# A gated long convolution and a ternary feed-forward of a decoder layer, run one after the other or merged into one stage

**Trace summary.** One profiled execution on the slowest core, in us unless ns is written; L12 is line 12 of the kernel. 1 busy time (PEld: TensorE's weight loads), 2 busy tenths in 40 slices (PEclk: granted clock), 3 DMA queues, 4 the chain that ended last, 5 costly groups with the idle time before them and its releaser, 6 DMA issues. The chain is left out here.

```text
span 1246.3 us, 21375 instructions
## 1 busy us (share of the span) xinstructions
PE 950.3 (76%) x6336; PEld 616.9 (49%) x6336; DVE 982.2 (79%) x1748; ACT 544.0 (44%) x1693; POOL 357.4 (29%) x485
## 2 busy tenths in 40 slices
PE   0485679897989797966548777777775499999996
PEld 0364456665666575744213332223332377777774
DVE  7655569897879788877649999999999586666664
ACT  0444577777777778776332222222221022222221
POOL 0000001010101011111128888888887111000011
PEclk9998889999999999977759999999999699999998
DMA  8237562433242424250012122111110501111100
GB/s 339 69 88 243 206 206 68 122 86 105 67 123 67 124 58 131 62 184 34 1 59 74 55 61 62 55 55 55 55 55 25 194 1 52 52 51 50 51 18 34
DMA packets 85115, 108.98 MB, mean 87 GB/s; under 512 B 9120, under 2 KB 70784, under 8 KB 83104
## 3 DMA queue, kind: packets, MB, share of 16 engines
q1 hardware_dynamic: 72640, 95.28, 25.1%
q10 hardware_dynamic: 12384, 12.58, 2.9%
HBM read 69.95 MB, written 21.10 MB: 73 GB/s over the span
## 5 line engine op out<-in xcount | busy, mean ns | idle before, releaser
L522 ACT ACTIVATE probs<-ps_s,neg_bias 128x256 f32<-128x256 f32 x512 | 236.0, 473 | 111.9 <-DVE neg_bias L628 76.4
L620 DVE TENSOR_REDUCE row_max<-ps_s 128x4 f32<-128x1024 f32 x128 | 156.3, 1221 | 82.9 <-PE ps_s L406 82.6
L794 PE MATMUL ps_conv<-prod_hi,toep 128*128 128x512 f16 x448 | 110.3, 387 | 86.9 <-DVE prod L885 48.0
L417 PE MATMUL ps_p<-x_hi,w_qkv 128*128 128x256 f16 x896 | 161.1, 278 | 17.4 <-DVE qk L640 17.4
L1087 PE MATMUL ps_h<-y_hi,ternary 128*128 128x256 f16 x704 | 159.9, 275 | 2.8 <-DVE y_lo L1244 2.8
L1087 PE MATMUL ps_h<-y_lo,ternary 128*128 128x256 f16 x704 | 159.8, 274 | 0.0
L588 POOL TENSOR_TENSOR o_lo<-o_whole,o_hi 128x256 f16<-128x256 f32 x32 | 21.9, 684 | 425.0 <-ACT o_hi L547 425.0
L825 ACT CAST prod_hi<-prod 128x1024 f16<-128x1024 f32 x32 | 33.5, 1047 | 242.9 <-DVE prod L885 229.8
L417 PE MATMUL ps_p<-x_lo,w_qkv 128*128 128x256 f16 x448 | 124.4, 278 | 0.0
L885 DVE TENSOR_TENSOR prod<-y1T,w_qkv 128x1024 f32 (+1 forms) x64 | 121.2, 1933 | 0.0
L794 PEld LDWEIGHTS ps_conv<-prod_hi,toep 128*128 128x128 f16 x448 | 40.0, 99 | 155.7 <-DVE prod L885 62.2
(11 more groups left out here) (150 smaller groups left out, 1984.1 us busy)
## 6 DMA issues: line engine op xcount, KB each, us to landing
stack<-qk SPq DMA_DIRECT2D x384, 64.0 KB, 2.0
w_chunk<-in_wffn SPq DMA_DIRECT2D x8, 1056.0 KB, 8.3
toeplitz<-filt_halves_dram ACTq DMA_DIRECT2D x8, 1024.0 KB
toep<-toeplitz SPq DMA_DIRECT2D x32, 256.0 KB, 2.6
w_part<-in_wffn SPq DMA_DIRECT2D x32, 176.0 KB, 2.4
x_stage<-in_xT SPq DMA_DIRECT2D x4, 1024.0 KB, 8.8
w_stage<-in_wproj SPq DMA_DIRECT2D x4, 1024.0 KB, 16.3
xT<-in_xT SPq DMA_DIRECT2D x8, 512.0 KB, 3.5
```

Source lines behind the costliest of these rows:

```text
L417: ins = pe.matmul(pair_sum(slot, now)[:, i, :], w4(w, w_at + i)[:, c, blk * P:blk * P + P], x[:, 1 - par, c * S:c * S + S], start=(c == 0 ...
L522: ins = act.activation(probs[:, slot % 4, w, s, :], ps_s[:, 2 * (slot % 2) + w, s, :], ACT.Exp, bias=neg_bias[:, slot % 2, w, s:s + 1], sc ...
L620: dve.tensor_reduce(row_max[:, hp], ps_s[:, 2 * hp:2 * hp + 2], AX, ALU.max).then_inc(max_done, 1)
L794: ins = pe.matmul(ps[:, par, lb, :], w, products[:, par, mb * B:mb * B + B].rearrange("p b i j -> p (b i j)"), start=all(x[0] != lb for x ...
```

**Old kernel.**

| | before |
|---|---|
| median time of 3 runs (lowest to highest) | 1250.95 us (1250.76 to 1252.59) |
| the profiled execution: time, span | 1248.07 us, 1246.3 us |
| mean granted TensorE clock | 0.941 of full speed |
| busy, all of the span: TensorE (PE) | 950.3 us, 76% |
| VectorE (DVE) | 982.2 us, 79% |
| ScalarE (ACT) | 544.0 us, 44% |
| GpSimd (POOL) | 357.4 us, 29% |

**Task.**

```python
def xattn(v, k, bias, x1, x2, num_heads):          # v: (B, D, L); k: (H, L), H = 32 filters; num_heads = 8
    vr, x1r, x2r = (t.reshape(B, H, 8, L) for t in (v, x1, x2))
    kv = vr[:, :, :, None, :] * x2r[:, :, None, :, :]                     # 8 x 8 products per filter
    y = irfft(rfft(kv, n=2 * L) * rfft(k, n=2 * L)[None, :, None, None, :], n=2 * L)[..., :L]   # causal convolution along L
    y = y + kv * bias.reshape(H, 8)[None, :, :, None, None]
    return jnp.einsum('bhijl,bhil->bhjl', y, x1r).reshape(B, D, L)        # gate by x1, sum over i

def ffn(x, w1, w3, w2):                                                   # weights rounded to -s, 0, +s; s = mean(abs(w))
    return (silu(x @ w1q.T) * (x @ w3q.T)) @ w2q.T                        # hidden width 1365

x = layernorm(x + attention(x, ...))                                      # x: (8, 256, 512), float32
x = layernorm(x + xattn(x, filters, bias, ctx, ctx, 8))                   # the 256 tokens are its D, the 512 channels its L
x = layernorm(x + ffn(x, w1, w3, w2))
```

**Patch.** Convolution and feed-forward become one stage. The operands of the convolution change places: the float16 halves of the products (one pair of batches, 2 x 64 columns) are stationary, and the Toeplitz rows of the filter move past them, so that PSUM holds 128 pairs by 512 channels; all four chunks go in float16 halves, and `toep_near` is gone. One unit is a filter and a pair of batches, 16 units are a period of four filters. VectorE gates a unit against rows of the context replicated by DMA, and TensorE adds the eight rows with a float32 matmul by a 0/1 matrix (`sum_gated`), straight into token order: after two filters `ps_r` holds 16 tokens of each of the 8 batches. The skip term is one more matmul per two filters. The 256 tokens of a period go through the feed-forward during the next period, one hidden chunk per unit from its sixth unit on. The code is unrolled, 10 periods of 16 slots in the order that `step` of each engine gives. `ternary` is prepared in 33 pieces in the first slots.

```diff
...
+TOEP_PARTS = 2 * FILTERS // TOEP_FILTERS
...
+                half, at = part % 2, part // 2 * TOEP_FILTERS
+                src = bass.AP(tensor=d["filt_halves"].tensor, offset=(half * FILTERS + at) * (D + P) + P,
+                              ap=[[D + P, TOEP_FILTERS], [-1, P], [1, D]])
+                dst = d["toeplitz"][at:at + TOEP_FILTERS, half]
...
+            ch.then(dve.tensor_tensor(t["conv_unscale"][:], unscale, t["unscale"][:, CK:CK + 1], ALU.mult))
...
+PAIRS_B = B // 2
+UNITS = FILTERS * PAIRS_B
+TOKENS = 2 * CH
+ROWS = FILTERS // 2
+TILE_UNITS = 4 * PAIRS_B
+TILES = FILTERS // 4
+GATED = 6
+TOEP_SLOTS = 3
...
+HID_AT, DOWN_LAG = 5, 2
+W_AT, U_AT, U_COPY_AT, Z_AT, Y1S_AT = (1, 9), (2, 10), (3, 11), (4, 12), (5, 13)
+RESID_AT, Y2_AT, Y2T_AT, Y2_HI_AT, Y2_LO_AT = (10, 2), (12, 4), (13, 5), (13, 5), (14, 5)
+SUM_AT, RESID3_AT, OUT_AT = 1, 2, 7
...
+def convolution_feed_forward(nc, t, d):
...
+        ps_c = ctx.enter_context(nc.psum_tensor("ps_c", [P, 2, D], F32))
+        ps_r = ctx.enter_context(nc.psum_tensor("ps_r", [P, D], F32))
+        ps_f = ctx.enter_context(nc.psum_tensor("ps_f", [P, D], F32))
+        ps_h = ctx.enter_context(nc.psum_tensor("ps_h", [P, 2, 2, S], F32))
+        ps_y = ctx.enter_context(nc.psum_tensor("ps_y", [P, 2, D], F32))
...
+        def slots(step):
+            for period in range(TILES + 2):
+                for u in range(TILE_UNITS):
+                    step(period, u, period * TILE_UNITS + u)
...
+            def load_rep(h):
+                wait(sp, gated_done, (h - 1) * PAIRS_B)
+                src = bass.AP(tensor=d["ctx_gate"].tensor, offset=h * 2 * CH * PAIRS_B * D,
+                              ap=[[PAIRS_B * D, 2 * CH], [0, CH], [1, PAIRS_B * D]])
+                sp.dma_start(rep[:, h % 2].rearrange("p b n -> p (b n)"), src).then_inc(rep_loaded[h % 2], 16)
...
+            def conv(n):
+                h, bp = n // PAIRS_B, n % PAIRS_B
+                if bp == 0:
+                    pe.wait_ge(toep_loaded[h % TOEP_SLOTS], 16 * (h // TOEP_SLOTS + 1))
+                    pe.wait_ge(lo_ready, 2 * h + 1)
+                wait(pe, gated_done, n - 1)
+                for mb in range(KC):
+                    if bp == 0 and mb == KC // 2:
+                        pe.wait_ge(lo_ready, 2 * h + 2)
+                    cols = slice(mb * B + 2 * bp, mb * B + 2 * bp + 2)
+                    for x, half in ((prod_hi, 0), (prod_hi, 1), (prod_lo, 0)):
+                        ins = pe.matmul(ps_c[:, n % 2, mb * P:D], x[:, h % 2, cols].rearrange("p b i j -> p (b i j)"),
+                                        toep[:, h % TOEP_SLOTS, half, 0:D - mb * P],
+                                        start=(mb == 0 and x is prod_hi and half == 0), stop=(mb == KC - 1 and x is prod_lo), skip_group_check=True)
+                ins.then_inc(conv_done, 1)
+            def sum_gated(h):
+                pe.wait_ge(gated_done, (h + 1) * PAIRS_B)
+                if h % 2 == 0:
+                    wait(pe, resid_done, h // 2)
+                for bp in range(PAIRS_B):
+                    n = h * PAIRS_B + bp
+                    ins = pe.matmul(ps_r[bp * 32:bp * 32 + 32, :], pick[:, h % 2, :], gated[:, n % GATED, :],
+                                    start=(h % 2 == 0), stop=(h % 2 == 1), skip_group_check=True)
+                ins.then_inc(sums_done, 1)
+            def skip_product(r):
...
+                pe.matmul(ps_f[:], skip_mix[:], gate_in[:], start=True, stop=True, skip_group_check=True).then_inc(u_done, 1)
+            def y2_transposes(r):
...
+            def hidden(k, c):
+                n = k * HC + c
+                if c == 0:
+                    pe.wait_ge(y2_lo_ready, 2 * k + 2)
+                if k == 0:
+                    pe.wait_ge(ternary_done, 3 * c + 2)
+                wait(pe, g_ready, n - 1)
+                for i in range(2):
                     for kc in range(KC):
                         for half, x in enumerate((y2_hi, y2_lo)):
...
+                            ins = pe.matmul(ps_h[:, n % 2, i, :], ternary[:, c, i, kc * P:kc * P + P], x[:, k % 2, kc, :],
                                             start=(kc == 0 and half == 0), stop=(kc == KC - 1 and half == 1), skip_group_check=True)
...
+            def down(k, c):
+                n = k * HC + c
+                pe.wait_ge(g_lo_ready, n + 1)
+                if k == 0:
+                    pe.wait_ge(ternary_done, 3 * c + 3)
                 if c == 0:
...
+                    wait(pe, resid3_done, 2 * k)
+                for s in range(2):
                     for half, x in enumerate((g_hi, g_lo)):
...
+                        ins = pe.matmul(ps_y[:, s, :], x[:, n % 4, s * P:s * P + P], ternary[:, c, 2, :],
...
+            def step(period, u, n):
+                if n < UNITS:
+                    conv(n)
+                if u % PAIRS_B == SUM_AT and 0 <= n // PAIRS_B - 1 < FILTERS:
+                    sum_gated(n // PAIRS_B - 1)
+                if n < UNITS and u in U_AT:
+                    skip_product(2 * period + U_AT.index(u))
+                if (r := row_half(Y2T_AT, period, u)) is not None:
+                    y2_transposes(r)
+                if (at := chunk_at(period, u, DOWN_LAG)) is not None:
+                    down(*at)
+                if (at := hidden_at(period, u)) is not None:
+                    hidden(*at)
...
+            def split(h, half):
+                act.wait_ge(prod_ready, 2 * h + half + 1)
+                wait(act, conv_done, (h - 1) * PAIRS_B)
+                at = slice(half * half_groups, (half + 1) * half_groups)
+                act.copy(prod_hi[:, h % 2, at], prod[:, at]).then_inc(hi_ready, 1)
...
+            def norm2(r):
+                pool.wait_ge(moments_done, r + 1)
+                s = r % 2
+                rsqrt(Chain(pool, rstd_chain, r * RSQRT_STEPS), pool, rstd[:, 0, s:s + 1], moments[:, 0, s, 1:2], [x[:, 0, s:s + 1] for x in nt])
...
+            def step(period, u, n):
+                if (r := row_half(RESID_AT, period, u)) is not None:
+                    norm2(r)
+                if u == RESID3_AT + 2 and period >= 2:
+                    norm3(period - 2)
+                if n < UNITS and u in W_AT:
+                    skip_input(2 * period + W_AT.index(u))
+                if n < UNITS and u in Z_AT:
+                    skip_gate(2 * period + Z_AT.index(u))
+                if n < UNITS and u in Y1S_AT:
+                    add_skip(2 * period + Y1S_AT.index(u))
+                if u % PAIRS_B < 2 and n // PAIRS_B + 1 < FILTERS:
+                    low(n // PAIRS_B + 1, u % PAIRS_B)
...
+            def product(h, half):
+                wait(dve, lo_ready, 2 * (h - 1) + half + 1)
+                at = slice(half * half_groups, (half + 1) * half_groups)
+                s = slice(h * CH, (h + 1) * CH)
+                dve.tensor_tensor(prod[:, at], y1T[:, at, s].unsqueeze(3).broadcast_to([P, half_groups, CH, CH]),
+                                  ctx_T[:, at, s].unsqueeze(2).broadcast_to([P, half_groups, CH, CH]), ALU.mult).then_inc(prod_ready, 1)
+            def gate(n):
+                h, bp = n // PAIRS_B, n % PAIRS_B
+                dve.wait_ge(conv_done, n + 1)
+                if bp == 0:
+                    dve.wait_ge(rep_loaded[h % 2], 16 * (h // 2 + 1))
+                if n >= GATED:
+                    dve.wait_ge(sums_done, (n - GATED) // PAIRS_B + 1)
+                dve.tensor_tensor(gated[:, n % GATED, :], ps_c[:, n % 2, :], rep[:, h % 2, bp, :], ALU.mult).then_inc(gated_done, 1)
...
+            def resid2_of(r):
+                k, s = r // 2, r % 2
+                dve.wait_ge(sums_done, 2 * r + 2)
+                dve.wait_ge(y1s_ready, r + 1)
+                wait(dve, y2T_done, r - 3)
+                wait(dve, stored, 32 * (k - 1))
+                dve.scalar_tensor_tensor(out=y2[:, k % 2, s, :], in0=ps_r[:], scalar=t["conv_unscale"][:, 0:1], in1=y1_rows[:, s, :],
+                                         op0=ALU.mult, op1=ALU.add).then_inc(resid_done, 1)
+                dve.wait_ge(resid_done, r + 1)
+                dve.bn_stats(stats[:, 0, s, :], y2[:, k % 2, s, :]).then_inc(stats_done, 1)
+                dve.wait_ge(stats_done, r + 1)
+                dve.bn_aggr(moments[:, 0, s, :], stats[:, 0, s, :]).then_inc(moments_done, 1)
+            def y2_of(r):
+                k, s = r // 2, r % 2
+                dve.wait_ge(rstd_chain, (r + 1) * RSQRT_STEPS)
+                dve.tensor_scalar(y2[:, k % 2, s, :], y2[:, k % 2, s, :], moments[:, 0, s, 0:1], rstd[:, 0, s:s + 1],
+                                  ALU.subtract, ALU.mult).then_inc(y2_ready, 1)
...
+            def step(period, u, n):
+                if 0 <= n - 1 < UNITS:
+                    gate(n - 1)
+                if (r := row_half(Y2_LO_AT, period, u)) is not None:
+                    y2_split(r)
+                if u % PAIRS_B < 2 and n // PAIRS_B + 1 < FILTERS:
```

(144 more changed lines are left out.)

572 lines of the change are left out of this document (153 added, 419 removed).

**Predicted.** TensorE was to bound the merged stage: 621 us start, 14 to the first convolution, 34 first period, 7 x 63.2 = 442, 8 + 30 last tokens, 14 tail, giving 1163; 5 us waits in 7 periods made 1198 us, range 1150 to 1245.

**Outcome.** Change in run time: +1.1%.

The changed kernel takes 1265.13 us (median of four runs, 1261.84 to 1267.42) where the kernel before takes 1250.86: a ratio of 1.0113, interval 1.0081 to 1.0145. It is slower, where 1198 us was forecast.

A forecast was written before the change was run, and what follows sets the result against it.

The forecast's parts named there:

- what bounds the middle: Full periods of the merged stage: TensorE the limit at 63.2 us, VectorE about 46 us, plus an estimated 5 us wait.
- the float32 products: Convolution in each period: 16 float32 sums and two skip products, 0.43 us each, 7.8 us on TensorE.
- the first period at 34 us: First period of the merged stage: TensorE's convolution units, float32 sums and skip products alone, 34 us.
- The way to a slower time that the forecast named: Each period: engines' orders don't overlap, VectorE's work delays TensorE, 7 x 21 us more, about 1345 us; slower had chance 0.13.
- the next period like the others: Second period: costed as one of seven full periods, 63.2 us each plus an estimated 5 us wait.
- the end at 52 us: After the last full period: the last tokens alone 8 + 30 us, then the tail of 14 us.
- the start: Entry to the merged stage: it begins at 621 us, with 14 us to the first convolution.

**Why the prediction was wrong.**

**The main cause.** The forecast was 1198 us, faster by 4%; the kernel took 1265 us, 1.1% slower. Two program orders at the ends of the merged stage, which the forecast did not cost, eat the gain. The first is the preparation of the ternary weights in the first two periods, 33 us: with 3 of 33 weight pieces prepared, these periods took 48.9 and 65.2 us instead of 68.3 and 79.1. The second is the down product ahead of the hidden products, about 15 us in the drain, where the last tokens pass through the feed-forward alone (75.5 us from the last unit to the end, 60.9 with the order turned round) and 1.3 us in each period between. With both orders mended the kernel took 1210.73 us, 0.9694 of the time before; that gave back 21 of the 33 us, and the 15 us.

**Right: what bounds the middle.** The forecast was that TensorE becomes the limit of the merged stage, with 63.2 us of work in a period and a wait of 5 us for the normalised rows. A period takes 66.3 us, with TensorE busy for 62.6 of them; VectorE, forecast at 46 us, is busy for 44.3. The 3.7 us of waits are four: 1.9 us are the normalised rows and their split, 1.5 us, not foreseen, are GpSimd's input to the skip product, and 0.3 us are the lower half of g, the gated hidden chunk.

**Right by luck: the float32 products.** Sixteen sums and two skip products of a period were priced at 7.8 us, 0.43 us each, from six rows of float32 matmuls in 2.74 us. Each of these products leaves two rows in the trace (six rows for a filter, where the kernel issues three), so one alone takes 0.86 us, and eighteen would be 15.4 us. But the sums run four side by side, 1.06 us for four, which the forecast did not count on either. The term measured 6.5 us of busy time.

**Wrong: the first period at 34 us.** That step counted TensorE's work alone. It took 68.3 us. 33 weight pieces, one in each slot, go from ScalarE to VectorE, and each engine's program order ties them to the convolution: ScalarE makes a mask behind the split of a product that VectorE has just made, and VectorE waits for that mask before it gates the next unit. When VectorE took each mask one slot later, its wait for masks in the first two periods fell from 40.5 to 15.1 us, the first period to 54.7 and the kernel to 1241 us. With three pieces left it was still 48.9 us, 15 over the forecast, most of it where those three are made. The low clock of the period (0.75 of full on average) is not the cause: at 0.97, with extra matmuls, the period still took 65.4 us. The way to a slower time that the forecast named, engines whose orders don't overlap, was the right kind, but it was placed in every period, at 21 us each and 1345 us in all; it happened in the first two only.

**Wrong: the next period like the others.** Forecast 68 us with its wait, measured 79.1; the other half of the weight pieces lies there, with the same ring of waits: product, split, mask, gate, next product.

**Wrong: the end at 52 us.** The last tokens alone were costed at 8 + 30 us of TensorE work and the tail at 14; measured 71.3. The chunk of the feed-forward takes 4.05 us there, of which 2.6 are matmuls: without a convolution unit between them, TensorE waits 1.27 us for the lower half of g in each chunk. With the hidden products first the chunk took 2.61 us, and that wait fell from 14.1 to 1.0 us in all. A further 5.3 us is one wait for the normalisation of the last rows, with nothing to cover it.

**Off both ways and nearly even: the start.** The stage began 6.5 us earlier than forecast (614.5 against 621 us; attention ended at 622.7 in the trace before). Four of the twelve 1 MB Toeplitz writes in attention are gone; with them put back attention ended at 621.4 us and the kernel took 1274, though the intervals of the two times overlap. But the first convolution came 24.8 us later, not 14. No row gives the 14: the kernel before began its first convolution 15.5 us after attention, with the upper float16 halves of the products, 4.4 us before GpSimd began the lower ones. In the changed kernel the first unit waits for the lower half, and GpSimd began it 10.5 us after a sum over partitions, with nothing shown as running between.

**The sum.** Start -6.5 + 10.8, first period +34, second +11, the six after it -6 (403 for 409), the end +19: 62 us, which takes 1198 to 1260; the traced span is 1261.2 us.

**What to carry to other kernels.**

When two stages are merged, cost the periods at either end by themselves: they hold work that the steady state does not have (weights to prepare, pipelines to fill) and lack the work that hid its waits. In such a period follow each value that passes between two engines through the program order of both; a value used in the very slot in which it is made closes a ring as long as all the work in it, and taking it one slot later opens it. An order of two independent products on TensorE that costs little while a third stands between them (0.3 us in a full period here) can cost on each step once that is gone (1.27 us in each chunk of the drain). Check how many rows of a trace one instruction of the program leaves before a price is read from them.

**What the runs showed of the hardware.**

GpSimd pays for a change between a sum over partitions and elementwise work, in time that no instruction shows. Into the sum it was 5.7 to 6.5 us in all kernels here. The Trainium skill, "GPSIMD Engine Reference", section "Instruction dispatch", tells of about 6 us for the first call of a freshly loaded kernel, with no visible instruction; the way in agrees in size, and came again (5.9 us) at a later sum of the same run. From the end of a sum to the next elementwise operation it was 10.2 to 13.5 us where that operation opens the merged stage, 7.7 us in the kernel before, and at most 6.9 us where the sum was made later inside the stage. What the longer gaps owe to the change and what to the entry into the stage stays open.

Four float32 matmuls with 128 x 32 weights, each to another quarter of PSUM's partitions, take 1.06 us together in the merged stage:

```profile
821.47 1.06 PE L894 MATMUL ps_r<-gated,pick 128*32 128x512 f32 x8
```

The eight rows are two for each matmul of the program; the first rows of the four start within 0.02 us of each other. With full weights, in the kernel before, a filter's three float32 matmuls of 512 columns left six rows, 0.43 us from one to the next, 0.86 us a matmul, so four one after the other would take 3.4 us. The Trainium skill, "TensorEngine Tiling (Array Packing)", section "Key Properties", says that tiles operate independently and in parallel, and its section "Theoretical Speedup" gives up to a factor of four for a dimension of at most 32; the trace agrees, with a factor of about 3.2.

Writes that nothing in a stage waits for can lengthen it: four of 1 MB beside attention's loads cost roughly 7 us when they lie in twelve slots (medians 1274 against 1265 us, with intervals that overlap), and about 22 us when packed into eight (1287 us; attention ended at 637.0 against 614.5 us). In ten other traces without them attention ended between 606 and 616 us.
